# A new order of work on four engines, with the halves of the second FFN matrix made for experts 4 to 7 first

## The chip, the cores and the metric

The kernel runs on one core of a Trainium2 chip. The metric is the device time of one execution in microseconds (us). Four engines matter: TensorE (PE) multiplies and transposes, VectorE (DVE) and ScalarE (ACT) do the elementwise work and read PSUM, GpSimd (POOL) does elementwise work between tensors in SBUF. SyncE (SP) only issues transfers. Each engine takes its own list of instructions strictly in order, and waits on semaphores for the others.

## The reference: one decoder layer

x has 4 sequences of 256 tokens of 128 features, ctx the same. Cut to what matters:

```python
x = layernorm(x + attn(x))       # gated linear recurrence and a gated MLP, weights ternary, activations in 8 bits
x = layernorm(x + xattn(x, ctx)) # cross attention, keys and values are ctx, then @ W.T + b
x = layernorm(x + ffn(x))

def ffn(x):                      # 8 experts, hidden 512, the best 2 of 8 weighted
    weights = softmax over the 2 largest of (x @ Wr + br)
    h = gelu(x @ W1[e] + b1[e])
    return sum over e of weights[:, e] * (h @ W2[e] + b2[e])
```

All 8 experts are computed for all tokens.

## The kernel before

**Tiling.** A tile is 128 tokens, so there are 8. The part ahead of the FFN goes in two units: unit 0 is tiles 0 to 3, unit 1 is tiles 4 to 7. Unit 1's gated MLP and attention (in the lists: `gate0:1` to `x2_t:2`) lie inside the FFN of unit 0, to fill engines there.

**FFN items.** `ITEMS` lists 17 items: items 0 and 1 are expert 0 for two tiles each, 2 to 8 are experts 1 to 7 for tiles 0 to 3, 9 to 16 are experts 0 to 7 for tiles 4 to 7. Item n has four steps `fc1:n:c` (a slice of 128 hidden features: three fp16 products, L1641, L1642, L1646), four `gelu:n:c` on ACT (L883), and four `fc2:n:j`, one for each tile. Items 0 to 4 take the second product in fp32 (L1670). From item 5 on (`SPLIT_FROM`) it is split in fp16: `high:n:c` (h_hi, on DVE to item 8, L1299, and on ACT from item 9, L891), `low:n:c` (the rest, written in `wide`: L697 on POOL for three of four slices, L1306 on DVE), and three products for each pair (L1672, L1673, L1674). `combine:n` (DVE, L1324) adds a result to `acc`. There are two slots for hidden activations and two PSUM banks each for fc1 and fc2.

**Halves of the weights.** W1 and W2 lie in SBUF in fp32 (`w_sb`). For each pair of experts n (0 to 3), `whigh:m:n` on ACT (L756) makes the fp16 high half and `wlow:m:n` on DVE (L1018) the rest; m is 0 for W1 and 1 for W2. Their scales come from `gram`, `sum_w`, `total_w`, `root_w`, `scale_w`. fc1 needs W1's halves from the first item on, fc2 needs W2's only from item 5 (expert 4), and those of experts 0 to 3 only from item 9.

**What sets the order.** `ORDER` holds a word list for each engine, written out in full; `order_of` reads it and each engine runs the steps in that order. The wait counts are worked out beside it. Steps that the prediction names: `means`, `mean_w`, `round`, `turn_w` (ternary weights: absolute sum L941, L944, L946; its total L1398; scale L952, L957; rounding L728 on ACT and L974 on DVE); `in_q`, `out_q`, `mlp_q` (quantise on DVE L1070, transpose on PE L1436, move on ACT L768); `res` (residual, squares of it on ACT L763); `gate` and `zsq`; `softmax` (ACT L859), `turn` (PE L1583, moved by ACT L864), `attend` (PE L1593), `ln2` and `x2` (L1283, L1093); `x2_t` (ACT L871); `router` (PE L1538, DVE L1230). `warm:n` is n products of zeros on PE (L1625) that nothing reads. `gelu_table` is a load of ScalarE's function table (L898).

Of the kernel before, what the change touches and what calls it, by code (L numbers as in the profile page):

```python
# [151 lines left out]

def made_by(where, n, c):

    made = [where(m, d) for m in range(SPLIT_FROM, n + 1) for d in range(CHUNKS) if m < n or d <= c]
    return sum(made), len(made) - sum(made), made[-1]
# [12 lines left out]
        fc1:0:2 res:1 fc1:0:3 fc1:1:0 router:0 fc1:1:1 fc2:0:0 fc1:1:2 fc1:1:3 fc2:0:1 fc1:2:0 fc2:1:0 fc1:2:1
        turn_gates:0 fc1:2:2 fc1:2:3 bias2:0 fc2:1:1 fc1:3:0 fc1:3:1 fc2:2:0 fc2:2:1 mlp_q:1 fc2:2:2 gate0:1 gate1:1  # L170
        fc1:3:2 fc1:3:3 fc2:2:3 gate2:1 fc1:4:0 fc1:4:1 gate3:1 fc2:3:0 fc2:3:1 fc1:4:2 fc1:4:3 fc2:3:2 fc2:3:3
        fc2:4:0 z_q0:1 z_q1:1 z_q2:1 z_q3:1 fc1:5:0 fc1:5:1 down:2 fc1:5:2 fc2:4:1 fc1:5:3 fc1:6:0 fc2:4:2 fc2:4:3
        fc1:6:1 x1:2 fc1:6:2 fc1:6:3 scores:2 fc1:7:0 fc1:7:1 turn:2 fc2:5:0 attend:2 fc2:5:1 fc1:7:2 fc1:7:3
        fc2:5:2 fc1:8:0 fc2:5:3 fc1:8:1 fc1:8:2 x2:2 fc1:8:3 fc2:6:0 fc2:6:1 fc2:6:2 fc1:9:0 fc1:9:1 fc2:6:3 fc1:9:2
        fc1:9:3 fc2:7:0 fc2:7:1 fc1:10:0 router:1 fc2:7:2 fc1:10:1 fc1:10:2 fc2:7:3 fc1:10:3 fc1:11:0 fc2:8:0
        fc2:8:1 fc2:8:2 fc1:11:1 fc1:11:2 fc2:8:3 fc1:11:3 fc1:12:0 fc2:9:0 fc2:9:1 turn_gates:1 fc2:9:2 fc1:12:1
        fc2:9:3 fc1:12:2 fc1:12:3 bias2:1 fc2:10:0 fc1:13:0 fc2:10:1 fc1:13:1 fc2:10:2 fc2:10:3 fc1:13:2 fc1:13:3
        fc2:11:0 fc1:14:0 fc2:11:1 fc2:11:2 fc2:11:3 fc1:14:1 fc1:14:2 fc2:12:0 fc2:12:1 fc1:14:3 fc2:12:2 fc2:12:3
# [1547 lines left out]
```

## Time and profile before

| | |
|---|---|
| median of 3 runs | 176.7 us (176.66, 176.70, 177.38) |
| profiled execution: its time | 177.44 us |
| its span, first to last instruction | 175.6 us |
| mean granted TensorE clock | 0.996 of full speed |
| busy in the span: PE, ACT, DVE, POOL | 160.7, 134.1, 132.9, 71.1 us |

The profiled execution took 1.84 us more than its span, and 0.74 us more than the median. In a row of the timeline stand the start, the time from first to last end, engine, line, operation, tiles (output<-inputs), how many instructions were merged, and, where the engine had been idle, for how long and on whom it waited. PE's matmuls overlap, so one row's time is longer than its share: an fc1 product of 512 columns starts 0.22 us after the one ahead, an fp16 product of fc2 0.056 us.

### The profile page before, as it was taken

The numbers are of one execution on the slowest core, as the hardware profiler recorded it, in microseconds if no ns is written. First come the engines' busy times: TensorE is split into PE (matmuls) and PEld (weight loads), VectorE is DVE, ScalarE is ACT, GpSimd is POOL, SyncE is SP. The second block draws the span as 40 slices with busy tenths as digits, with TensorE's granted clock in tenths as the row PEclk, the third lists the DMA queues.
The fourth block names the chain that finished last, engine by engine and source line by source line (L and its number), as shares of the span: only waits on it lengthen the run. The fifth ranks groups of instructions, "written<-read, shape, count | busy, mean of one in ns | idle before, by whom it ended". The sixth has DMA issues, their size and how long they took to land.

```text
span 175.6 us, 4030 instructions
## 1 busy us (share of the span) xinstructions
PE 160.7 (92%) x1425; PEld 116.3 (66%) x1425; DVE 132.9 (76%) x433; ACT 134.1 (76%) x319; POOL 71.1 (40%) x76
## 2 busy tenths in 40 slices
...
DMA packets 11141, 7.17 MB, mean 41 GB/s; under 512 B 906, under 2 KB 10098, under 8 KB 11122
## 3 DMA queue, kind: packets, MB, share of 16 engines
q1 hardware_dynamic: 10162, 6.47, 12.6%
q10 hardware_dynamic: 960, 0.46, 1.0%
...
## 4 chain that ended last, share of the span: by engine, by line
PE 68%; DVE 16%; ACT 8%; issue 3%; DMA 3%; POOLq 0%; POOL 0%; DVEq 0%; ACTq 0%
PE Y L1670 8%; PE H L1641 8%; PE H L1646 8%; PE H L1642 8%; PE Y L1672 6%; PE Y L1674 6%; PE Y L1673 6%; ACT junk L763 3%; DMA xt<-in_x 3%; PE Y L1625 2%; PE B L1436 1%; PE A L1551 1%; DVE q_d L1070 1%; PE A L1593 1%; PE A L1538 1%
## 5 line engine op out<-in xcount | busy, mean ns | idle before, releaser
L883 ACT ACTIVATE hid<-H,b_T,w_in_scale 128x512 f32<-128x512 f32 (+1 forms) x64 | 46.9, 759 | 11.3 <-PE H L1646 9.1
L697 POOL TENSOR_TENSOR wide<-hid,h_hi 128x512 f16<-128x512 f32 x35 | 41.6, 1212 | 20.6 <-ACT h_hi L891 13.1
L1672 PE MATMUL Y<-w_hi,h_hi 128*128 128x128 f16 x176 | 30.8, 219 | 0.0
L1673 PE MATMUL Y<-w_lo,h_hi 128*128 128x128 f16 x176 | 30.8, 219 | 0.0
L1674 PE MATMUL Y<-w_hi,wide 128*128 128x128 f16 x176 | 30.8, 219 | 0.0
L1625 PE MATMUL Y<-idle 128*128 128x384 bf16 x140 | 28.2, 342 | 0.0
L1641 PE MATMUL H<-x_hi,w_hi 128*128 128x512 f16 (+1 forms) x64 | 23.9, 373 | 0.1
L1646 PE MATMUL H<-x_lo,w_hi 128*128 128x512 f16 (+1 forms) x64 | 23.8, 372 | 0.0
L1642 PE MATMUL H<-x_hi,w_lo 128*128 128x512 f16 (+1 forms) x64 | 23.8, 372 | 0.0
L1306 DVE TENSOR_TENSOR wide<-hid,h_hi 128x512 f16<-128x512 f32 x13 | 11.2, 865 | 13.0 <-ACT h_hi L891 13.0
L891 ACT ACTIVATE h_hi<-hid 128x512 f16<-128x512 f32 x32 | 18.6, 621 | 2.2 <-PE Y L1674 2.1
L1625 PEld LDWEIGHTS Y<-idle 128*128 128x128 bf16 x140 | 14.4, 106 | 8.8 <-issue 2.4
L1672 PEld LDWEIGHTS Y<-w_hi,h_hi 128*128 128x128 f16 x176 | 17.3, 98 | 2.7
L1673 PEld LDWEIGHTS Y<-w_lo,h_hi 128*128 128x128 f16 x176 | 17.2, 98 | 2.5
L1674 PEld LDWEIGHTS Y<-w_hi,wide 128*128 128x128 f16 x176 | 17.2, 98 | 0.0
L1670 PEld LDWEIGHTS Y<-w_sb,hid 128*128 128x128 f32 x128 | 15.6, 192 | 1.1 <-ACT hid L883 0.2
L1670 PE MATMUL Y<-w_sb,hid 128*128 128x128 f32 x128 | 16.2, 276 | 0.0
L1324 DVE SCALAR_TENSOR_TENSOR acc<-Y,gate_s,acc 128x128 f32<-128x128 f32 x44 | 12.3, 342 | 2.4 <-PE Y L1674 1.8
L1646 PEld LDWEIGHTS H<-x_lo,w_hi 128*128 128x128 f16 x64 | 6.3, 98 | 7.1
L650 POOL TENSOR_TENSOR rstd<-lnv,minus_half 128x2 f32<-128x2 f32 (+1 forms) x6 | 4.9, 818 | 14.6 <-DVE lnv L1088 14.6
L1018 DVE SCALAR_TENSOR_TENSOR w_lo<-w_sb,w_up,w_hi 128x1024 f16<-128x1024 f32 x8 | 10.0, 1281 | 0.0
L1641 PEld LDWEIGHTS H<-x_hi,w_hi 128*128 128x128 f16 x64 | 6.3, 99 | 4.1 <-ACT hid L883 1.2
...
## 6 DMA issues: line engine op xcount, KB each, us to landing
...
```

Source lines behind the costliest of these rows:

```text
L697: v.tensor_tensor(h_lo[:, n % 2, c, 0:cols], hid[:, n % 2, c, 0:cols], h_hi[:, n % 2, c, 0:cols], ALU.subtract).then_inc(h_lo_pool, 1)
L883: a.activation(hid[:, n % 2, c, 0:cols], fc1_bank(n, c)[:, 0:cols], ACT.Gelu, scale=w_in_scale[:, g, 0, l:l + 1], bias=b1_T[:, e * CHUNKS ...
L891: a.activation(h_hi[:, n % 2, c, 0:cols], hid[:, n % 2, c, 0:cols], ACT.Copy).then_inc(h_hi_act, 1)
L1324: v.scalar_tensor_tensor(acc[:, t, :], bank, gate[:, t, e:e + 1], acc[:, t, :], ALU.mult, ALU.add).then_inc(combined, 1)
L1625: t_.matmul(warm, idle[:, 0:P], idle[:, 0:3 * P], start=True, stop=True)
L1641: t_.matmul(bank, w_hi[0][:, e, cols], x_hi, start=True, stop=False)
L1642: t_.matmul(bank, w_lo[0][:, e, cols], x_hi, start=False, stop=False)
L1646: t_.matmul(bank, w_hi[0][:, e, cols], x_lo, start=False, stop=True).then_inc(fc1_done, 1)
L1670: last = t_.matmul(bank, hid[:, n % 2, c, cols], w_sb[1][:, e, rows], start=(c == 0), stop=(c == CHUNKS - 1))
L1672: t_.matmul(bank, h_hi[:, n % 2, c, cols], w_hi[1][:, e, rows], start=(c == 0), stop=False)
L1673: t_.matmul(bank, h_hi[:, n % 2, c, cols], w_lo[1][:, e, rows], start=False, stop=False)
L1674: last = t_.matmul(bank, h_lo[:, n % 2, c, cols], w_hi[1][:, e, rows], start=False, stop=(c == CHUNKS - 1))
```

## The change

In the code three places change: a table of the places in which W2's pairs are made, and the two waits that count them.

```diff
+SPLIT_PLACE = ((0, 1, 2, 3), (2, 3, 0, 1))
+def halves_made(m, n):
+    return SPLIT_PLACE[m][n] + 1
...
-                dve.wait_ge(w_hi_ready[m], n + 1)
+                dve.wait_ge(w_hi_ready[m], halves_made(m, n))
...
-                        pe.wait_ge(w_lo_ready[0], e // WLOAD + 1)
+                        pe.wait_ge(w_lo_ready[0], halves_made(0, e // WLOAD))
...
-                        pe.wait_ge(w_lo_ready[1], e // WLOAD + 1)
+                        pe.wait_ge(w_lo_ready[1], halves_made(1, e // WLOAD))
```

All four word lists are new. They hold the same steps as before, 203 on PE (its `warm` steps aside, they are the same too), 185 on ACT, 159 on DVE, 58 on POOL; the products of zeros are 137 in place of 140. Two lines of it, PE's beginning:

```diff
-        warm:13 means:0 warm:9 turn_w:0 means:1 warm:17 means:2 warm:5 in_q:0 in_deq:0 turn_w:1 warm:1 if:0 warm:7
+        warm:13 means:0 warm:8 means:1 warm:20 means:2 turn_w:0 warm:3 in_q:0 in_deq:0 warm:2 if:0 turn_w:1 warm:1
```

Line numbers of the changed kernel are 8 higher from there on. Three places, each as it stands before and after.

**The beginning on DVE.** Before, from the last of `mean_w:0` (omf_scale) to `means:2` (L944, L946); the second `means` had run ahead of this:

```order
L967 TENSOR_SCALAR omf_scale<-omf_bias 128x1
L974 TENSOR_SCALAR wraw<-wraw 128x128 x2
L1032 TENSOR_SCALAR peakq_in<-peak_in 128x4
L1041 TENSOR_SCALAR tail_in<-ssx_in 128x4
L1048 SCALAR_TENSOR_TENSOR var_in<-ssu_in,tail_in 128x4
L952 TENSOR_SCALAR wmean<-Y 128x2
L957 RECIPROCAL wscale<-wmean 128x2
L944 TENSOR_REDUCE wabs<-wraw 128x1
L946 TENSOR_REDUCE wabs<-wraw 128x1
```

DVE, the same place after the change:

```order
L975 TENSOR_SCALAR omf_scale<-omf_bias 128x1
L949 TENSOR_REDUCE wabs<-wraw 128x2
L960 TENSOR_SCALAR wmean<-Y 128x2
L965 RECIPROCAL wscale<-wmean 128x2
L982 TENSOR_SCALAR wraw<-wraw 128x128 x2
L1040 TENSOR_SCALAR peakq_in<-peak_in 128x4
L1049 TENSOR_SCALAR tail_in<-ssx_in 128x4
L1056 SCALAR_TENSOR_TENSOR var_in<-ssu_in,tail_in 128x4
L952 TENSOR_REDUCE wabs<-wraw 128x1
L954 TENSOR_REDUCE wabs<-wraw 128x1
```

`means:1` went behind `mean_w:0`, and `mean_w:1` ahead of the rounding of the first two matrices.

**The attention of unit 0 on ACT.** Before, from the move of the first turned probabilities (wide<-H0) to x2_hi; w1_hi and w2_hi are the high halves:

```order
L864 ACTIVATE wide<-H0 128x512
L756 ACTIVATE w2_hi<-w2_sb,w_up 128x1024
L859 ACTIVATE prob,prob_sum<-B0,negmax 128x256 x2
L864 ACTIVATE wide<-H1 128x512
L756 ACTIVATE w1_hi<-w1_sb,w_up 128x1024
L898 ACT_TABLE_LOAD
L898 ACTIVATE gelu_idle<-ones 128x1
L768 ACTIVATE qT_d<-B1 128x512
L868 ACTIVATE x2_hi<-H0 128x256
```

ACT, the same place after, to x2_t:0 (x1_T<-H0):

```order
L872 ACTIVATE wide<-H0 128x512
L764 ACTIVATE w2_hi<-w2_sb,w_up 128x1024
L867 ACTIVATE prob,prob_sum<-B0,negmax 128x256 x2
L906 ACT_TABLE_LOAD
L906 ACTIVATE gelu_idle<-ones 128x1
L872 ACTIVATE wide<-H1 128x512
L764 ACTIVATE w2_hi<-w2_sb,w_up 128x1024
L776 ACTIVATE qT_d<-B1 128x512
L876 ACTIVATE x2_hi<-H0 128x256
L764 ACTIVATE w2_hi<-w2_sb,w_up 128x1024
L879 ACTIVATE x1_T<-H0 128x256
```

The table load moved ahead of the second move (`turn:1`), and a pair of W2 stands between `x2:0` and `x2_t:0`, where none stood.

**The attention of unit 1 on PE.** Before, `attend:2` and the first products of `fc2:5:1` (12 in all, then `fc1:7:2`):

```order
L1593 MATMUL A1<-vw,wide 128x128 x4
L1593 MATMUL B1<-vw,wide 128x128 x4
L1672 MATMUL Y1<-w2_hi,h_hi 128x128
L1673 MATMUL Y1<-w2_lo,h_hi 128x128
L1674 MATMUL Y1<-w2_hi,wide 128x128
```

PE, the same place after:

```order
L1601 MATMUL A1<-vw,wide 128x128 x4
L1601 MATMUL B1<-vw,wide 128x128 x4
L1649 MATMUL H0<-x2_hi,w1_hi 128x512
L1650 MATMUL H0<-x2_hi,w1_lo 128x512
L1654 MATMUL H0<-x2_lo,w1_hi 128x512
L1649 MATMUL H1<-x2_hi,w1_hi 128x512
L1650 MATMUL H1<-x2_hi,w1_lo 128x512
L1654 MATMUL H1<-x2_lo,w1_hi 128x512
L1680 MATMUL Y1<-w2_hi,h_hi 128x128
```

`fc1:7:2` and `fc1:7:3` went ahead of `fc2:5:1`.

## Rows read from the trace of the kernel before

**Rows 1.** The page, part 1: busy us, share of the span, instructions.
```profile
PE 160.7 (92%) x1425; PEld 116.3 (66%) x1425; DVE 132.9 (76%) x433; ACT 134.1 (76%) x319; POOL 71.1 (40%) x76
```

**Rows 2.** Busy time by stretch: length, PE, PEld, DVE, ACT, POOL, PEclk, DMA.
```profile
69.00:100.00 31.00, 31.00 (x232) 24.46 (x231) 27.44 (x82) 26.22 (x59) 5.32 (x5) 1.00 0.01 1
125.00:166.00 41.00, 41.00 (x488) 30.93 (x486) 23.61 (x71) 36.23 (x61) 27.63 (x25) 1.00 0.03 9
```

**Rows 3.** Timeline, PE, 10 to 14 us.
```profile
10.96 2.92 PE L1625 MATMUL Y<-idle 128*128 128x384 bf16 x17
13.72 0.28 PE L1398 MATMUL Y<-wabs,ones 128*128 128x2 f32 x2
```

**Rows 4.** Timeline, DVE and POOL, 7 to 15 us.
```profile
7.93 0.15 DVE L952 TENSOR_SCALAR wmean<-Y 128x2 f32<-128x2 f32 x1
8.93 1.65 DVE L974 TENSOR_SCALAR wraw<-wraw 128x128 f32<-128x128 f32 x2
12.26 0.51 DVE L946 TENSOR_REDUCE wabs<-wraw 128x1 f32<-128x352 f32 x1
14.37 0.14 DVE L1056 SCALAR_TENSOR_TENSOR step_in<-root_in,peakq_in 128x4 f32<-128x4 f32 x1
9.24 1.26 POOL L657 TENSOR_TENSOR u<-xt,norm_w 128x512 f32<-128x512 f32 x1
```

**Rows 5.** Timeline, DVE, ACT and PE, 21 to 33 us.
```profile
29.13 0.16 DVE L1056 SCALAR_TENSOR_TENSOR step_out<-root_out,peakq_out 128x4 f32<-128x4 f32 x1 [1.12 <-POOL root_out L646]
31.03 0.60 ACT L768 ACTIVATE qT_d<-B 128x512 bf16<-128x512 f32 x1 [0.29 <-PE B L1436]
32.80 0.34 ACT L763 ACTIVATE junk<-res 128x128 bf16<-128x128 f32 x1
21.12 0.66 PE L1436 MATMUL A<-ident,q_d 128*128 128x128 f32 x4
```

**Rows 6.** Timeline, DVE, 43 to 47 us.
```profile
43.85 0.17 DVE L994 TENSOR_SCALAR w_power<-w_norm 128x4 int32<-128x4 int32 x1
46.79 0.15 DVE L1056 SCALAR_TENSOR_TENSOR step_z<-root_z,peakq_z 128x4 f32<-128x4 f32 x1
```

**Rows 7.** Timeline, ACT, 60 to 66 us.
```profile
60.12 0.20 ACT L859 ACTIVATION_READ_ACCUMULATOR prob<-B,negmax 128x1 f32 x1
60.85 0.60 ACT L864 ACTIVATE wide<-H 128x512 f32<-128x512 f32 x1 [0.53 <-PE H L1583]
61.34 1.14 ACT L756 ACTIVATE w_hi<-w_sb,w_up 128x1024 f16<-128x1024 f32 x1
62.50 1.28 ACT L898 ACT_TABLE_LOAD   x1
65.25 0.38 ACT L871 ACTIVATE x_T<-H 128x256 f32<-128x256 f32 x1 [0.49 <-DVE x_lo L1291]
```

**Rows 8.** Timeline, PE and ACT, 108 to 112 us.
```profile
109.37 1.06 PE L1593 MATMUL B<-vw,wide 128*128 128x128 f32 x8
108.52 1.28 ACT L883 ACT_TABLE_LOAD   x1
109.82 1.45 ACT L883 ACTIVATE hid<-H,b_T,w_in_scale 128x512 f32<-128x512 f32 x2
110.26 0.22 PE L1672 MATMUL Y<-w_hi,h_hi 128*128 128x128 f16 x1
```

**Rows 9.** Timeline, DVE and ACT, 92 to 125 us.
```profile
92.62 3.67 DVE L1018 SCALAR_TENSOR_TENSOR w_lo<-w_sb,w_up,w_hi 128x1024 f16<-128x1024 f32 x3
119.20 1.52 DVE L1306 TENSOR_TENSOR wide<-hid,h_hi 128x512 f16<-128x512 f32 x1
122.09 0.59 ACT L871 ACTIVATE x_T<-B 128x512 f32<-128x512 f32 x1
124.84 0.19 DVE L1230 TENSOR_TENSOR lg<-A,br_bc 128x32 f32<-128x32 f32 x1 [0.91 <-PE A L1538]
```

**Rows 10.** Timeline, PE, the last item's first product.
```profile
167.35 0.22 PE L1672 MATMUL A<-w_hi,h_hi 128*128 128x128 f16 x1 [0.60 <-DVE wide L1306]
```

More of the change, by code:

```diff
@@ L169 @@
[L169 to L178, printed above, removed]
@@ new lines @@
+        z_q1:0 z_q2:0 warm:1 down:0 o:1 z_q3:0 warm:5 down:1 sum_w:1 warm:1 x1:0 warm:1 scores:0 warm:5 x1:1 turn:0
+        scores:1 attend:0 warm:1 turn:1 warm:7 attend:1 out_q:1 x2:0 warm:2 fc1:0:0 fc1:0:1 warm:1 x2:1 fc1:0:2
+        res:1 fc1:0:3 fc1:1:0 fc1:1:1 router:0 fc2:0:0 fc1:1:2 fc1:1:3 fc2:0:1 fc1:2:0 fc1:2:1 fc2:1:0 turn_gates:0
+        fc1:2:2 fc1:2:3 bias2:0 fc2:1:1 fc1:3:0 fc1:3:1 fc2:2:0 fc1:3:2 fc1:3:3 mlp_q:1 fc2:2:1 gate0:1 gate1:1
+        fc2:2:2 fc1:4:0 gate2:1 fc2:2:3 gate3:1 fc1:4:1 fc2:3:0 fc2:3:1 fc1:4:2 fc1:4:3 fc2:3:2 fc2:3:3 fc1:5:0
@@ L197 @@
         high:16:0 high:16:1 gelu:16:2 gelu:16:3 high:16:2 high:16:3""",
     "DVE": """
-        in_u:0 means:0 in_peak:0 means:1 mean_w:0 round:0 in_var:0 mean_w:1 means:2 mean_w:2 in_q:0 round:1 round:2
-        in_peak:1 in_var:1 if:0 in_deq:0 in_q:1 swish:0 scan:0 gain:0 if:1 o:0 out_peak:0 in_deq:1 out_var:0 out_q:0
-        key_masks res:0 mlp_peak:0 mlp_var:0 gram:0 vw:0 mlp_q:0 vw:1 total_w:0 swish:1 gate0:0 gate1:0 zsq0:0
-        zsq1:0 gate2:0 gate3:0 scale_w:0 zsq3:0 zsq2:0 z_var:0 gram:1 z_inv:0 quant_z:0 scan:1 gain:1 down:0 o:1
@@ L203 @@
-        x1:0 total_w:1 down:1 out_peak:1 scores:0 x1:1 scale_w:1 wlow:0:0 turn:0 out_var:1 scores:1 ln2:0 turn:1
-        out_q:1 x2:0 ln2:1 x2_lo:0 x2:1 x2_lo:1 res:1 router:0 wlow:1:0 weigh:0 mlp_peak:1 mlp_var:1 scale_gates:0
-        wlow:0:1 bias2:0 combine:0 combine:1 mlp_q:1 wlow:1:1 wlow:0:2 gate0:1 zsq0:1 gate1:1 zsq1:1 gate2:1 gate3:1
-        zsq2:1 zsq3:1 z_var:1 combine:2 z_inv:1 quant_z:1 wlow:1:2 wlow:1:3 wlow:0:3 down:2 combine:3 x1:2 high:5:0
-        high:5:1 combine:4 high:5:2 scores:2 high:5:3 high:6:0 low:5:3 high:6:1 high:6:2 turn:2 ln2:2 high:6:3 x2:2
@@ L208 @@
[L208 to L211 removed]
+        in_u:0 means:0 in_peak:0 mean_w:0 means:1 mean_w:1 round:0 in_var:0 means:2 mean_w:2 in_q:0 in_deq:0
@@ new lines @@
+        in_peak:1 round:1 round:2 in_var:1 if:0 in_q:1 swish:0 scan:0 gain:0 o:0 out_peak:0 in_deq:1 out_var:0
+        gram:0 out_q:0 key_masks total_w:0 res:0 mlp_peak:0 scale_w:0 mlp_var:0 vw:0 if:1 mlp_q:0 vw:1 swish:1
+        gate0:0 gate1:0 zsq0:0 zsq1:0 gate2:0 gate3:0 zsq3:0 zsq2:0 z_var:0 gram:1 z_inv:0 quant_z:0 scan:1 gain:1
+        down:0 o:1 x1:0 total_w:1 down:1 out_peak:1 scores:0 x1:1 scale_w:1 out_var:1 wlow:0:0 scores:1 turn:0 ln2:0
+        turn:1 out_q:1 x2:0 ln2:1 x2_lo:0 x2:1 x2_lo:1 res:1 router:0 wlow:1:2 weigh:0 mlp_peak:1 mlp_var:1 wlow:0:1
@@ new lines @@
+        bias2:0 combine:0 wlow:1:3 mlp_q:1 combine:1 wlow:0:2 gate0:1 gate1:1 gate2:1 zsq1:1 gate3:1 scale_gates:0
+        zsq3:1 zsq2:1 zsq0:1 z_var:1 combine:2 z_inv:1 quant_z:1 wlow:1:0 wlow:0:3 wlow:1:1 down:2 combine:3 x1:2
+        high:5:0 high:5:1 combine:4 high:5:2 scores:2 high:5:3 high:6:0 low:5:3 high:6:1 high:6:2 turn:2 ln2:2
+        high:6:3 low:6:3 x2:2 high:7:0 high:7:1 x2_lo:2 combine:5 high:7:2 high:7:3 router:1 low:7:3 high:8:0
+        high:8:1 high:8:2 combine:6 high:8:3 low:8:3 combine:7 low:9:3 weigh:1 scale_gates:1 combine:8 final:0
```

55 lines of the change are left out of this document (29 added, 26 removed).

## The prediction, made before the changed kernel was run

> **What bounds the kernel now.** I read the page's busy times first, then busy time by stretch, then the timelines of the four engines side by side. The page has PE busy for 160.7 of 175.6 us [rows 1], but a third of its beginning is products of zeros, so that share says little. The table by stretch says more: from 69 to 100 us and from 125 to 166 us PE is busy for every microsecond, at a granted clock of 1.00, while ACT is busy for 36.23 of the last 41 us and DVE and POOL are far below [rows 2]. So the kernel has two parts. Up to about 69 us a chain runs through all four engines, one step after another, and PE only fills in. From 69 us on PE is the bound: its list holds the same products before and after, so its length is fixed but for waits. At the end PE waits once, for DVE's last low half, and starts the last item at 167.35 us [rows 10]; behind it comes a fixed tail on DVE and POOL and the store. The time is thus the start of the FFN, plus fixed work, plus PE's waits in it, plus the tail.
>
> **The named part, W2's halves.** In the kernel before, the last three of all pairs are made on DVE from 92.62 us for 3.67 us, so until 96.29 us, W2's pair for experts 4 and 5 among the first of them. The first product that reads it is that of item 5, and PE does that just ahead of `attend:2`, whose second half starts at 109.37 us [rows 8, 9]. There are over 10 us of slack, and the later pairs are needed later still. Eight pairs of halves on each engine remain eight, so the new order of experts is worth 0. Its use is only that it lets a pair be made elsewhere. All that can move the time is the new word lists.
>
> **Part 1, the beginning: 1.1 us earlier.** PE has 17 products of zeros that start at 10.96 us and end when `means:2` starts, 13.72 us: 2.76 us, or 0.162 each [rows 3]. DVE had given `means:2` its sums at 12.77 us (12.26 + 0.51), so the zeros held PE 0.95 us too long, and `in_q:0` on DVE began only at 14.37 us [rows 4]. In the new order `mean_w:0` comes ahead of `means:1` on DVE. It took 7.93 to 8.93 us [rows 4] and can start some 0.3 earlier, since a sum of 0.33 no longer stands ahead of it; the second sum then ends near 9.0, PE's `means:1` is done near 9.3, and 20 zeros at 0.162 end at 12.5 us. DVE: the rounding of two matrices is held by POOL as before, to 10.50 (9.24 + 1.26), and ends at 10.8 instead of 10.58 (8.93 + 1.65) [rows 4]; the variance (0.35) and the sums of the two MLP matrices (about 1.35, the second of them the row at 12.26) follow, to 12.5. `means:2` runs at 12.6 in place of 13.72, and `in_q:0` starts at 13.3 in place of 14.37: 1.07 us won.
>
> What the row shows of the hold: two roundings that want about 0.27 each take 1.65 us together and end 0.08 after POOL's product does [rows 4]. Whether the small instructions of `mean_w:1`, now under the same product of POOL, are held too, no row shows. If not, the gain is 1.07; if all are, everything behind them starts at 10.50 and the gain is 0.6. I take 1.07, because a total and its scale (L952, L957) are of 2 columns and one reads PSUM. The Trainium skill, "SBUF — State Buffer", section "SBUF: two separate sides", says that the port pair shared by VectorE and GpSimd is an exclusive lock, taken by GpSimd instructions and by VectorE's in a two-port mode or with two SBUF inputs. By that rule the trace's rounding is held, which agrees with 1.65 us, and L952 is not held; the sum by it is the 1.07, and by the widest reading of it the 0.6.
>
> **Part 2, to the first MLP: 0.5 of it is kept.** Until `out_q:0` each step of the chain follows the one before, some with less in the way (`if:1` left DVE ahead of `o:0`), but `gram:0` (1.3 us) now stands on DVE while POOL takes its root. I carry 0.93 at DVE's 29.13 us and 0.95 at ACT's move of `out_q:0`, 31.03 us [rows 5]. Then ACT's list has a trap. Before, ACT turned to the squares of `res:0` at 32.80, which is 1.17 us after the end of that move at 31.63 [rows 5]. Now `in_q:1` is moved by ACT ahead of the squares, and PE transposes it only behind `res:0`. The path from the end of the move is `res:0` on PE (0.3), four transposes 0.66 and a move of about 0.6 [rows 5], with handoffs 1.6 us, so 0.4 to 0.45 are lost. 0.95 less 0.4 leaves 0.5 to 0.55 at the MLP's first quantisation.
>
> **Part 3, the gated MLP and unit 0's attention: 0.6 more.** `scale_w:0`, five small instructions from 43.85 us and 0.49 long, stood between the last gate and the last two peaks on DVE, ahead of everything; and `gram:1` (1.3 us) held `z_inv` to 46.79 although its root was in [rows 6]. In the new list `scale_w:0` has run long before. I take 0.49, and about 0.1 more because the first square of the gates starts sooner on ACT. With 0.5 of part 2 that makes 1.1 us at the softmax, whose second part then ends at 59.2 in place of 60.32 (60.12 + 0.20) [rows 7].
>
> **Part 4, the table load ahead of `turn:1`: most of it is lost on one path, little on the other.** Before, ACT waited 0.53 us for PE and moved `turn:1` at 60.85; the load of 1.28 came behind, at 62.50, after a pair of W1 (1.14) [rows 7]. Now the load and its idle use (1.4 together) stand ahead of the move: 59.2 + 1.4 = 60.5 for the move, 0.35 earlier than before, not 1.1. `attend:1` gets 0.35. DVE's `ln2:1` had waited longer for its own turn than for `attend:1`, by about 0.5, so it gets 0.85. On ACT what comes behind is free of the load, but a pair of W2 (about 1.05 without overlap) stands between `x2:0` and `x2_t:0`. `x2:0` ends near 63.45, the pair near 64.5, and `x2_t:0` starts there in place of 65.25 [rows 7]: 0.75 us earlier. PE cannot start `fc1:0:1` sooner, and the rest of the first items hangs on it. **The FFN starts 0.75 us earlier.** If part 1 gave only 0.6, the same walk ends at 0.3.
>
> **Part 5, PE's waits in the FFN: 0.5 later.** Before, PE had none [rows 2]. The one that I can see in the new list is behind `attend:2`. ACT loads gelu's table at 108.52 for 1.28 and starts `gelu:7:0` at 109.82, about 0.76 long; `fc1:7:2` needs its end, 110.58. PE leaves `attend:2` at 110.26 and had `fc2:5:1` to do (0.67) [rows 8]. Now `fc1:7:2` stands there first, so PE waits until 110.65, 0.4 us. Both sides move with the chain through the softmax, so the wait stays whatever the start. `gate2:1` is also 0.65 nearer to `gate0:1` in PE's list than before, and I take 0.1 for that. The other steps that moved in the FFN find their data ready by 0.2 us or more when PE's list is laid along the rows; each is priced 0, hidden under PE's own products, and could be up to 0.5 without its cover. The final stretch is in nearly the same order on every engine: PE's wait ahead of 167.35 and the tail stay [rows 10].
>
> **The sum.** -0.75 + 0.4 + 0.1 = -0.25 us, on the profiled 177.44: 177.2 us. The median of the runs is 0.74 below the profiled execution, so 176.7 - 0.25 = **176.45 us**. About 0.5%, 0.9 us, is what a measurement of this kernel can tell from no change.
>
> **The rivals.**
> - *What I forecast*, most of the gain refunded, 0.55: 176.45, with 175.8 to 177.2 from the two bounds of part 1 and from 0.1 to 1.0 of waits.
> - *The refund does not come*, 0.20. `fc1:7:2` finds its activation because ACT's chain comes out ahead of PE there, and the pair of W2 ahead of `x2_t:0` costs nothing. Then 0.75 to 1.1 us are kept: 175.6 to 175.95. For it: ACT is idle for 0.5 us and more several times in that stretch. Against: the chain from the first `gelu:6` through both table loads is back to back on ACT.
> - *The start brings nothing*, 0.12. The gain of part 1 is held by POOL and what is left goes in ACT's `in_q:1` and table load: start 0 to 0.2 earlier, waits 0.5, so 177.0 to 177.2, within the bound.
> - *Slower: DVE waits for unit 1's router*, 0.13. Before, DVE made `low:7:3` at 119.20 and `high:8` behind it, and took the router's result at 124.84 [rows 9]. Now `router:1` stands ahead of `low:7:3` in DVE's list. `fc2:7:0` needs `low:7:3`, and `high:8`, `low:8` queue behind. If PE gives the router's result by 120.4, as its place two steps earlier and ACT's `x2_t:2` ahead of `gelu:9:0` let me expect, `low:7:3` ends at 122 and PE wants it at 122.8: free. It decides from about 121.2 on, and each microsecond later is a microsecond. If ACT's `x2_t:2` stayed at its 122.09 us [rows 9] it would cost 2.5, so 177.6 to 179.
>
> That the named change does nothing by itself is part of all four.
>
> **Range and chances.** The forecast's own range is 175.8 to 177.2. Reaching to the fast rival (175.6) and into the slow one gives 175.4 to 177.9 for 8 in 10. Faster than 175.8: the second rival and a little of the first, 0.22. Slower than 177.6: the fourth and a little for waits that I did not find, 0.15. Within: 0.63.
>
> **What the changed kernel's profile would show.** PE's `means:2` near 12.6 and DVE's `in_q:0` near 13.3, not 14.37. ACT's squares of `res:0` near 32.2, waiting for its `in_q:1`. `z_inv` near 45.7. On ACT the table load right behind the second softmax, and `turn:1` near 60.5. `fc2:0:0`, the first product on line 1670's step, 0.75 earlier than in the trace of before. One wait of PE for ACT's `hid` of about 0.4 behind `attend:2`. The last item's start near 167.1. I am wrong if `in_q:0` starts after 13.9, if PE's waits in the FFN add up to more than 1 us or less than 0.2, or if the granted clock falls anywhere below 1.00 in PE's new pauses of up to 0.5 us in the beginning, which no row of before shows.

## The result, and the profile after

The changed kernel takes 177.38 us (median of 12 runs, 176.97 to 178.20), the kernel before 176.68 beside it (median of 12, 175.93 to 177.38). The ratio is 1.0052, 95% interval 1.0033 to 1.0072: it is slower by 0.5%, which is 0.70 us between the two medians and 0.92 by the ratio, where I had forecast 0.25 us faster. The time lies inside the range of 175.4 to 177.9, but the forecast was no measurable difference, and there is one. The profiled execution took 178.20 us, the longest of the 12 and 0.82 over their median; its span is 176.4.

PE is as busy as before, and the share says as little. Columns of the second view: length, PE, PEld, DVE, ACT, POOL, PEclk, DMA. The third view is the kernel before from 100 to 125 us, which [rows 2] leave out.

```profile
PE 160.8 (91%) x1422; PEld 116.2 (66%) x1422; DVE 135.2 (77%) x433; ACT 134.0 (76%) x319; POOL 74.3 (42%) x76
```
```profile
69.00:100.00 31.00, 31.00 (x233) 24.76 (x233) 26.91 (x82) 25.84 (x60) 6.16 (x5) 1.00 0.01 1
100.00:125.00 25.00, 24.79 (x218) 17.32 (x217) 19.61 (x62) 19.29 (x33) 14.77 (x13) 1.00 0.01 1
125.00:167.00 42.00, 42.00 (x508) 32.11 (x507) 27.19 (x67) 37.12 (x62) 30.51 (x26) 1.00 0.03 8
```
```profile
100.00:125.00 25.00, 24.98 (x234) 18.21 (x234) 20.06 (x56) 19.41 (x32) 16.11 (x13) 1.00 0.01 1
```

**The beginning** (answers to [rows 3, 4]). Timeline of DVE, of POOL and of PE. `in_q:0` starts at 14.09 us, 0.28 before its 14.37, where I wanted 1.07. The roundings run free (0.34), but the small operation behind them takes 1.25 us, to the end of POOL's product, and the sums for `means:2` (L952, L954) start only at 11.90. PE's 20 zeros end ahead of them. The chain had been late before that: the 13 zeros ahead of `means:0` took 4.37 us, and `means:0` ran at 7.54, 0.82 after DVE had its sums ready (6.30 + 0.42).

```profile
10.12 0.34 DVE L982 TENSOR_SCALAR wraw<-wraw 128x128 f32<-128x128 f32 x2
10.38 1.25 DVE L1040 TENSOR_SCALAR peakq_in<-peak_in 128x4 f32<-128x4 f32 x1
11.90 0.95 DVE L952 TENSOR_REDUCE wabs<-wraw 128x1 f32<-128x768 f32 x1
14.09 0.14 DVE L1064 SCALAR_TENSOR_TENSOR step_in<-root_in,peakq_in 128x4 f32<-128x4 f32 x1
```
```profile
10.34 1.27 POOL L665 TENSOR_TENSOR u<-xt,norm_w 128x512 f32<-128x512 f32 x1
```
```profile
3.38 4.37 PE L1633 MATMUL Y<-idle 128*128 128x384 bf16 x13
7.54 0.37 PE L1406 MATMUL Y<-wabs,ones 128*128 128x2 f32 x2
13.33 0.38 PE L1406 MATMUL Y<-wabs,ones 128*128 128x2 f32 x2 [0.25 <-DVE wabs L954]
```

**To the MLP** (answers to [rows 5]): DVE's `step_out` at 28.97 (29.13), the move of `out_q:0` at 30.86 (31.03). ACT moves `in_q:1` first and turns to the squares of `res:0` 0.08 later than before.

```profile
28.97 0.15 DVE L1064 SCALAR_TENSOR_TENSOR step_out<-root_out,peakq_out 128x4 f32<-128x4 f32 x1
```
```profile
32.39 0.60 ACT L776 ACTIVATE qT_d<-A 128x512 bf16<-128x512 f32 x1 [0.44 <-PE A L1444]
32.88 0.30 ACT L771 ACTIVATE junk<-res 128x128 bf16<-128x128 f32 x1
```

**The attention of unit 0 on ACT** (answers to [rows 7]): the load stands at 60.02, `turn:1` moves at 61.43 (before 60.85, forecast 60.5), and the pair of W2 holds `x2_t:0` to 65.48 (before 65.25, forecast 64.5).

```profile
60.02 1.28 ACT L906 ACT_TABLE_LOAD   x1
61.43 0.58 ACT L872 ACTIVATE wide<-H 128x512 f32<-128x512 f32 x1
64.45 1.15 ACT L764 ACTIVATE w_hi<-w_sb,w_up 128x1024 f16<-128x1024 f32 x1
65.48 0.38 ACT L879 ACTIVATE x_T<-H 128x256 f32<-128x256 f32 x1
```

**PE's waits in the FFN** (answers to [rows 8, 10]). Behind `attend:2` PE waits for ACT's `hid`, and the last item starts at 168.06 in place of 167.35. From the last product ahead (109.68 and seven more at 0.11, so 110.46) to 110.93 is 0.47, of which 0.36 is wait.

```profile
109.68 1.06 PE L1601 MATMUL B<-vw,wide 128*128 128x128 f32 x8
110.93 0.39 PE L1649 MATMUL H<-x_hi,w_hi 128*128 128x512 f16 x1 [0.20 <-ACT hid L891]
168.06 0.22 PE L1680 MATMUL A<-w_hi,h_hi 128*128 128x128 f16 x1 [0.60 <-DVE wide L1314]
```

**Where the time went, by stretches.** Behind `step_out` these stretches repeat to 0.02 us from kernel to kernel wherever the lists are the same. The one to `step_out` does so too, but for e2 below, with 15.18 in place of 14.76; `in_q:0` itself moves from run to run. So behind `step_out` differences of starts read off the timelines say more than a median does. "Softmax" is the first row of unit 0 on ACT's softmax line (L859 before), which is its table load, "its end" the start of the last row of unit 0 on that line, fc2 the first product on L1670's step, "last" the first product of the last item.

| us | in_q:0 | to step_out | to step_mlp | to step_z | to softmax | to its end | to fc2 | to last |
|---|---|---|---|---|---|---|---|---|
| before | 14.37 | 14.76 | 8.19 | 9.47 | 7.07 | 6.26 | 9.11 | 98.12 |
| after | 14.09 | 14.88 | 8.26 | 9.23 | 6.92 | 6.42 | 9.58 | 98.68 |
| difference | -0.28 | +0.12 | +0.07 | -0.24 | -0.15 | +0.16 | +0.47 | +0.56 |

The sum is +0.71, which is 168.06 against 167.35; the tail is 8.3 us in both.

### The profile page after: what moved, and what is told of

Same layout as the page of the kernel before. It is cut to its first block, busy times and chain, and to the rows that moved or that the text cites. A ratio compares the mean times of both kernels' runs of the same rounds, so it can differ in the third digit from the quotient of the medians.

```text
span 176.4 us, 4024 instructions
## 1 busy us (share of the span) xinstructions
PE 160.8 (91%) x1422; PEld 116.2 (66%) x1422; DVE 135.2 (77%) x433; ACT 134.0 (76%) x319; POOL 74.3 (42%) x76
## 4 chain that ended last, share of the span: by engine, by line
PE 66%; DVE 14%; ACT 13%; issue 3%; POOL 1%; POOLq 0%; DVEq 0%; ACTq 0%
PE Y L1678 8%; PE H L1649 8%; PE H L1654 8%; PE H L1650 8%; PE Y L1680 6%; PE Y L1682 5%; PE Y L1681 5%; PE Y L1633 2%; ACT junk L771 2%; PE B L1444 1%; ACT qT_d L776 1%; PE A L1559 1%; PE Y L1620 1%; PE B L1470 1%; PE H L1538 1%
## 5 line engine op out<-in xcount | busy, mean ns | idle before, releaser
L705 POOL TENSOR_TENSOR wide<-hid,h_hi 128x512 f16<-128x512 f32 x35 | 42.9, 1245 | 19.7 <-ACT h_hi L899 10.7
L1633 PEld LDWEIGHTS Y<-idle 128*128 128x128 bf16 x137 | 14.2, 106 | 8.6 <-issue 2.4
L1314 DVE TENSOR_TENSOR wide<-hid,h_hi 128x512 f16<-128x512 f32 x13 | 12.1, 937 | 10.1 <-ACT h_hi L899 10.0
## 6 DMA issues: line engine op xcount, KB each, us to landing
wraw<-in_L_attn_w_down SPq DMA_DIRECT2D x1, 176.0 KB, 6.5
```

Source lines behind the costliest of these rows:

```text
L705: v.tensor_tensor(h_lo[:, n % 2, c, 0:cols], hid[:, n % 2, c, 0:cols], h_hi[:, n % 2, c, 0:cols], ALU.subtract).then_inc(h_lo_pool, 1)
L1633: t_.matmul(warm, idle[:, 0:P], idle[:, 0:3 * P], start=True, stop=True)
```

## The experiments

The kernel before ran beside every one, and its median was 176.35 to 177.26 us from batch to batch, so read the ratios. Changes are in the word lists unless shown otherwise. Every experiment has 12 runs, e11 has 6. The stretch values quoted are differences of starts in each run's own trace, and an experiment's line numbers are up to 8 higher or 1 lower than those of before.

### First batch: which part of the lists

**e1**, before plus the named change alone:

```diff
 ACT
-... whigh:0:0 whigh:1:0 quant_z:0 ... o:1 whigh:0:1 out_var:1 ... turn:0 whigh:1:1 softmax:1 turn:1 whigh:0:2
+... whigh:0:0 whigh:0:1 quant_z:0 ... o:1 out_var:1 ... turn:0 whigh:1:2 softmax:1 turn:1 whigh:1:3
-gelu:2:2 gelu:2:3 whigh:1:2 whigh:1:3 whigh:0:3
+gelu:2:2 whigh:0:2 gelu:2:3 whigh:1:0 whigh:1:1 whigh:0:3
```

> The kernel before with the named change alone: W2's pairs made in the order 4-5, 6-7, 0-1, 2-3. Since the scales of experts 4 to 7 come only after the second group's norm, the early place of W2's first pair on ACT goes to a pair of W1, the place behind it stays empty, and a pair of W1 is made in the FFN instead. Nothing else moves. Theory (all of the loss is in the new word lists elsewhere): 176.7 us, within 0.2 of before. Rival (the named change itself costs, since ACT has one pair more to make inside the FFN, 1.1 us of it): 177.2 to 177.8, with a wait of PE for hid between 75 and 90 us.

176.71 us, ratio 1.0015 (0.9991 to 1.0040): no difference that can be told. But its parts are not zero. The stretch to the softmax is 6.92 (before 7.07), since ACT's place behind `o:1` is empty, and the FFN is 98.59 (98.12), since ACT makes a pair more there: three in a row, and PE waits for the move of `mlp_q:1`.

```profile
76.47 3.21 ACT L763 ACTIVATE w_hi<-w_sb,w_up 128x1024 f16<-128x1024 f32 x3
```
```profile
81.54 0.32 PE L1523 MATMUL A<-gate_T,qT_d 128*128 128x352 bf16 x1 [0.31 <-ACT qT_d L775]
```

**e2**, the old lists up to `fc2:0:0`, the new ones behind; **e3**, the reverse.

> Word lists of before up to the first product of item 0's fc2, those of the changed kernel from there on (W2's pairs keep the old order of experts). Theory (the FFN's two waits are the larger part of the loss): PE's first fc2 product where it was before, 69.2 us; then the waits at gate2:1 (0.12) and behind attend:2 (0.36) and the rest as in the changed kernel: 177.1 to 177.25 us, 0.5 over before. Rival (the loss is made in the beginning): 176.7.

> The changed kernel's word lists up to the first product of item 0's fc2, those of before from there on (W2's pairs in the new order of experts). Theory: the FFN starts 0.15 us later than before (69.38 against 69.23) and loses nothing in it, so 176.8 to 176.95 us. With the run above the two excesses add up to the changed kernel's 0.7 to 0.9. Rival (the FFN start is where the loss is): 177.3. Forecast as it stood in the prediction (start 0.75 earlier): 175.95.

e2: 176.85 us, 1.0028 (1.0004 to 1.0052), FFN stretch 98.68. e3: 176.89 us, 1.0020 (1.0000 to 1.0039), FFN stretch 98.11, and its stretches ahead of it are those of the changed kernel, 9.58 the last. The loss is in both halves, 0.56 in the FFN and about 0.4 ahead of it, and they add up. e2's stretch to `step_out` is an exception, and no part of that loss: 15.18, though its lists there are those of before. POOL's product held its `var_in` for 1.21 us at 9.65, so ACT came to the squares of unit 1 and to `round:2` late, and moved `in_q:0` 2.55 us after DVE's `step_in`, not 1.79 as in e6 below.

**e4**, one step of PE put back:

```diff
-attend:2 fc1:7:2 fc1:7:3 fc2:5:1 fc1:8:0 fc2:5:2
+attend:2 fc2:5:1 fc1:7:2 fc1:7:3 fc1:8:0 fc2:5:2
```

> The changed kernel with one step of PE put back: fc2:5:1 ahead of fc1:7:2 and fc1:7:3, behind attend:2. Theory: the wait of 0.36 us for gelu:7:0 is covered again, PE runs without a pause from 110.5 to 112 us, and the time is 0.36 below the changed kernel, 177.0 us. Rival (the wait is off the path, because a later wait for ACT takes it back, the chain of activations through the two table loads being back to back): 177.35.

177.46 us, 1.0047 (1.0023 to 1.0071); FFN stretch 98.74. My theory missed: the wait behind `attend:2` is gone, and one of 0.47 stands ahead of `fc1:8:0` instead. Three slices of fc1 now follow each other, ACT takes about 0.7 us for each activation and has only two banks to empty. e3, which has before's whole order there (`fc2:5:2` too ahead of `fc1:8:0`), has neither. PE, and ACT, of e4:

```profile
111.53 0.38 PE L1653 MATMUL H<-x_lo,w_hi 128*128 128x512 f16 x1
112.22 0.38 PE L1648 MATMUL H<-x_hi,w_hi 128*128 128x512 f16 x1 [0.31 <-ACT hid L890]
```
```profile
109.34 1.44 ACT L890 ACTIVATE hid<-H,b_T,w_in_scale 128x512 f32<-128x512 f32 x2
111.30 1.45 ACT L890 ACTIVATE hid<-H,b_T,w_in_scale 128x512 f32<-128x512 f32 x2 [0.52 <-PE H L1653]
```

These traces brought what I had not looked for. e1 and e2 have before's beginning word for word, and their `in_q:0` stands at 13.35 and 13.22, not at 14.37. In e1 POOL's product came late (its g_norm_w landed at 10.07) and the roundings took 0.57 us in place of 1.65; DVE then waited for w_gate.

```profile
8.43 0.57 DVE L981 TENSOR_SCALAR wraw<-wraw 128x128 f32<-128x128 f32 x2
11.16 0.95 DVE L951 TENSOR_REDUCE wabs<-wraw 128x1 f32<-128x768 f32 x1 [1.25 <-DMA wraw<-in_L_attn_w_gate]
```

New theory: [rows 4] caught one collision of POOL's product with the roundings, which most executions don't have. (e2 had another, with `var_in`; it left `in_q:0` early and cost 0.43 at `step_out`.)

### Second batch: the collision, and the table load

**e5** and **e7** tie POOL's product to the end of `mean_w:0`, in the kernel before and in the changed one, and move POOL's `gw_half`, with its wait for g_norm_w, from ahead of the product to behind it; **e6** puts the product behind the root.

```diff
 e5, e7:
-            pool.wait_ge(norm_loaded[1], 16)
-            n = step.mark(v.tensor_scalar(gw_half[:], norm_w[:, 1, :], 0.5, None, ALU.mult))
-            pool.wait_ge(pool_step, n)
...
+                        pool.wait_ge(omf_set, 1)
                         v.tensor_tensor(u[k][:], xu[k], every_tile(norm_w[:, 0, :], PT[k]), ALU.mult).then_inc(u_pool["in"], 1)
+                        pool.wait_ge(norm_loaded[1], 16)
+                        n = step.mark(v.tensor_scalar(gw_half[:], norm_w[:, 1, :], 0.5, None, ALU.mult))
+                        pool.wait_ge(pool_step, n)
 e6, POOL:
-in_u:1 in_var:0
+in_var:0 in_u:1
```

> The kernel before, with POOL's product for unit 1 (u, 1.27 us) tied to the end of mean_w:0 on DVE, so that it always runs beside the roundings of the first two ternary matrices (gw_half's load is waited for behind it and not ahead). Theory (the 13.72 us of means:2 in the trace of before was one collision of that product with the roundings, in one execution; then turn_w:0, means:1 and the 17 zeros all shift): roundings 1.5 to 1.7 us, in_q:0 at 1.0 us behind where it stands without the collision (14.2 to 14.4 against 13.2 to 13.4), time 177.2 to 177.5, 0.7 to 0.9 over before's median. Rival (the zeros hold means:2 in every execution, as the prediction took it): as before, 176.5.

> The kernel before, with POOL's root of in_var:0 ahead of its product for unit 1. The product then starts near 10.5 us in every execution, behind roundings, variance and mean_w:1. Theory: roundings 0.57 us in every execution, PE's 17 zeros start near 9.4, w_gate's landing (11.0 to 11.2) sets means:2 at 12.5 and in_q:0 at 13.3; the time is the lower part of before's runs, 176.2 to 176.4, and the spread of the runs is under 1 us (before: 175.6 to 177.6). Rival (the spread has another cause, such as the landing of x): the same median and spread as before, 176.5.

> The changed kernel with the same tie of POOL's product to the end of mean_w:0. Theory: its beginning does not care, since roundings are no longer ahead of means:1 and w_gate's landing sets means:2; in_q:0 at 13.1 to 13.5, time as the changed kernel, 177.2 to 177.5. Against the kernel before with the same tie it is then level or up to 0.3 faster, that is, the gain that the prediction read is there if and only if the collision is. Rival (small SBUF operations of mean_w:1 are held under the product and all behind them shifts): in_q:0 at 13.8 or later, 177.9.

e5: 177.07 us (176.90 to 177.73), 1.0033 (1.0011 to 1.0055). e6: 176.17 us (175.93 to 176.49), 0.9976 (0.9955 to 0.9997). e7: 177.30 us (176.98 to 177.86), 1.0035 (1.0011 to 1.0059). The kernel before ran 35 times beside them: 26 runs lie from 175.71 to 176.74 and 9 from 177.21 to 177.52, none between (in the first batch's 35 the groups run together). With the product always late the upper group is gone, with the product always in the way the lower one is. How many runs fall in the upper group differs from batch to batch: 7 of 23 (177.42 and up) beside the third, none of 17 beside e12. DVE, POOL and PE of e5, then of e6:

```profile
8.53 1.57 DVE L974 TENSOR_SCALAR wraw<-wraw 128x128 f32<-128x128 f32 x2
13.89 0.14 DVE L1056 SCALAR_TENSOR_TENSOR step_in<-root_in,peakq_in 128x4 f32<-128x4 f32 x1
```
```profile
8.76 1.26 POOL L654 TENSOR_TENSOR u<-xt,norm_w 128x512 f32<-128x512 f32 x1 [5.61 <-DVE omf_scale L967]
```
```profile
10.47 2.92 PE L1625 MATMUL Y<-idle 128*128 128x384 bf16 x17
```
```profile
9.00 0.52 DVE L973 TENSOR_SCALAR wraw<-wraw 128x128 f32<-128x128 f32 x2
11.19 0.51 DVE L945 TENSOR_REDUCE wabs<-wraw 128x1 f32<-128x352 f32 x1
13.30 0.14 DVE L1055 SCALAR_TENSOR_TENSOR step_in<-root_in,peakq_in 128x4 f32<-128x4 f32 x1
```
```profile
9.89 2.92 PE L1624 MATMUL Y<-idle 128*128 128x384 bf16 x17
12.64 0.28 PE L1397 MATMUL Y<-wabs,ones 128*128 128x2 f32 x2
```

In e5 the zeros start at 10.47, behind `turn_w:0` and `means:1`, which wait for the roundings. That is the whole path of [rows 3]. I expected `in_q:0` at 14.2 or later and got 13.89; x landed 0.6 us earlier than in the trace of before (DVE's first operation on it starts at 5.44 against 6.01). e7 shows the roundings held too (1.04 us), but behind `mean_w:1`, and `in_q:0` at 13.25. By these starts the new beginning is 0.64 faster than the forced collision (13.89 to 13.25) and level with the free one (13.30). But x landed at 5.44 in e5, 5.72 in e7 and 5.95 in e6. Counted from there `in_q:0` takes 8.45, 7.53 and 7.35 us: 0.92 faster than with the collision, 0.18 slower than without. The medians agree: e7 is 0.23 over e5 and 1.13 over e6, while from `in_q:0` to the last item it takes 154.01 us against 152.98 and 153.00. That leaves 0.80 faster and 0.12 slower for the beginning. The forecast's gain is there only when the collision is.

**e8**, the changed kernel with `turn:1` ahead of the load:

```diff
-gelu_table turn:1 whigh:1:3
+turn:1 gelu_table whigh:1:3
```

> The changed kernel with turn:1 ahead of gelu's table load on ACT, as before. Theory (from the end of the second softmax to the first fc2 product the changed kernel takes 9.58 us against 9.11, because the move of turn:1 and with it attend:1, ln2:1 and x2:1 wait for the load): that stretch is 9.1 to 9.3 again, and the time 0.3 to 0.45 under the changed kernel, 176.95 to 177.1. Rival (the pair of W2 between x2:0 and x2_t:0 alone makes the stretch long): the stretch stays 9.5 to 9.6 and the time 177.4.

177.46 us, 1.0074 (1.0044 to 1.0105): no gain. `turn:1` moves 0.53 behind the softmax again, yet the stretch to fc2 is 9.46 in place of 9.58; ACT's pair holds `x2_t:0`. Three of its 12 runs, at 178.65 to 178.97, have a mean granted clock of 0.984 or 0.985, where the other nine have 0.990 or more, and they pull the ratio up; no trace shows where the clock fell in them.

```profile
64.14 1.15 ACT L763 ACTIVATE w_hi<-w_sb,w_up 128x1024 f16<-128x1024 f32 x1
65.18 0.38 ACT L878 ACTIVATE x_T<-H 128x256 f32<-128x256 f32 x1
```

### Third batch: the pair, the zeros, the first quantisation

```diff
 e9, after, ACT:
-x2:0 whigh:1:0 x2_t:0 ... whigh:0:2 gelu:2:3
+x2:0 x2_t:0 ... whigh:0:2 gelu:2:3 whigh:1:0
 e10, e6 with, PE:
-means:1 warm:17 means:2
+means:1 warm:10 means:2
 e11, before with e6's POOL list, DVE (the other lists to match):
-round:0 in_var:0 mean_w:1 means:2 mean_w:2 in_q:0 round:1 round:2 in_peak:1 in_var:1 if:0
+in_var:0 mean_w:1 round:0 in_q:0 round:1 means:2 mean_w:2 if:0 ...
```

> The changed kernel with W2's pair (whigh:1:0, 1.15 us on ACT) taken from between x2:0 and x2_t:0 and made behind gelu:2:3 instead, inside the FFN; the table load stays ahead of turn:1. Theory: ACT's x2_t:0 then waits for DVE's x_lo only and starts near 0.4 to 0.55 us sooner, so that the stretch from the end of the second softmax to the first fc2 product is 9.1 to 9.2 us in place of 9.58, and the time is 0.4 under the changed kernel, 176.9 to 177.0; unless the pair now makes PE wait inside the FFN, which would show as a wait for hid between 76 and 84 us and give it back. Rival (the late turn:1 alone keeps the stretch long): 9.5 and 177.35.

> The kernel before with POOL's root ahead of its product (as in the run e6) and 10 products of zeros in place of 17 ahead of means:2. In e6 DVE gave means:2 its sums at 11.7 us and the zeros kept PE to 12.64. Theory: means:2 runs as soon as the sums are there, 0.3 to 0.9 us sooner depending on when w_gate lands, in_q:0 at 12.4 to 13.0, time 175.5 to 175.9, 0.3 to 0.6 under e6. Rival (the zeros keep the clock up and the shorter run of them costs it, so that the granted clock in the page's first slices falls below 0.9): no gain or a loss.

> The kernel before with the first quantisation no longer behind the sums of the MLP's matrices. DVE: in_var:0, mean_w:1, round:0, in_q:0, round:1, and only then means:2 and mean_w:2; POOL: the root ahead of the product; ACT and PE: in_q:0 and in_deq:0 ahead of round:2 and means:2; unit 1's in_q, if and g go into later gaps. Theory: in_q:0 starts at the end of the first root, 10.3 to 11.2 us in place of 13.3, DVE's first gate product (line of uf) near 15 in place of 17.1, and the time is 1.2 to 2.3 us below before, 174.2 to 175.3, if unit 1's steps find gaps. Rival (unit 1's steps and key_masks, pushed back, fall onto the chain between the residual and the MLP): 175.5 to 176.5.

e9: 177.76 us, 1.0058 (1.0038 to 1.0078). The stretch to fc2 is 9.47, 0.11 less again, and the pair in the FFN costs the wait that I had named (FFN stretch 99.20):

```profile
79.49 0.39 PE L1648 MATMUL H<-x_hi,w_hi 128*128 128x512 f16 x1 [0.31 <-ACT hid L890]
```

e10: 175.99 us, **0.9954 (0.9929 to 0.9978)**, the fastest version, ahead of both kernels. `means:2` runs at 11.90 in place of 12.64 and the clock holds. Of the 0.64 at `in_q:0` 0.20 is left at `step_out` (27.85 against 28.05), because ACT then sets the pace: the squares of unit 1 and the 1.59 us of `round:2` stand ahead of its move of `in_q:0`.

```profile
11.90 0.38 PE L1397 MATMUL Y<-wabs,ones 128*128 128x2 f32 x2
```

e11: 179.79 us, 1.0168 (1.0126 to 1.0210), a plain miss against 174.2 to 175.3. `in_q:0` did start at 10.98, but under POOL's product, which held its first operation 1.22 us; then `if:1` on DVE, ahead of `res:0`, waited 1.99 for its inputs, and the granted clock fell to 0.7 in the page's slice from 22 to 27 us.

```profile
10.98 1.22 DVE L1055 SCALAR_TENSOR_TENSOR step_in<-root_in,peakq_in 128x4 f32<-128x4 f32 x1 [0.80 <-POOL root_in L645]
31.67 0.69 DVE L1120 TENSOR_TENSOR wide<-B,deq_bc 128x512 f32<-128x512 f32 x1 [1.99 <-remote]
```

### Last three: the entry of the FFN, and a fall of the clock

**e12** joins the changed kernel's lists up to the attention (with e6's POOL order, 12 zeros in place of 20 ahead of `means:2`, and a pair of W2 behind `z_q3:0`) to before's lists from there, with W2's pairs in the old order. **e13** is the changed kernel with e8's and e9's edits together. **e14** is e12 with more zeros on PE and nothing else:

```diff
-warm:5 down:1 sum_w:1 warm:1 x1:0 warm:1 scores:0
+warm:8 down:1 sum_w:1 warm:2 x1:0 warm:6 scores:0
```

> What the runs so far say is good, together: the changed kernel's lists up to unit 0's attention (scale_w:0 early, the first square of the gates ahead of gate2), POOL's root ahead of its product, 12 zeros in place of 20 ahead of means:2; the pairs of halves in their old order, with a pair of W2 in the old gap behind z_q3; from unit 0's attention on the lists of before (turn:1 ahead of the table load, no pair between x2:0 and x2_t:0, fc2:5:1 ahead of fc1:7:2). W2's pairs keep the old order of experts. Theory, by stretches: from step_mlp to step_z 9.2 us (before 9.47), from step_z to the softmax 7.05, to the end of the second softmax 6.26, from there to the first fc2 product 9.11 (changed kernel 9.58), FFN to the start of the last item 98.12 (changed kernel 98.68); in_q:0 at 12.4 to 12.9. Time 175.7 to 175.95, 0.1 to 0.3 below the run with the late product and fewer zeros, 0.4 to 0.5% below before. Rival (the entry of the FFN is long for another reason of the changed lists): that stretch over 9.3 and the time 176.2 or more.

> The changed kernel with both changes of e8 and e9: turn:1 ahead of the table load, and W2's pair out of the gap between x2:0 and x2_t:0. Each alone took only 0.11 us off the stretch from the end of the second softmax to the first fc2 product (9.47 against 9.58; before 9.11). Theory (two chains of the same length, one through turn:1, attend:1, ln2:1 and x2_lo, one through ACT's pair, so that only both together pay): 9.1 us for that stretch, and the pair inside the FFN still costs its 0.5 of a wait, so 177.3 to 177.5. Rival (a third step, such as wlow:0:0 ahead of turn:0 on DVE, sets the stretch): 9.4 or more.

> The run e12 with PE's products of zeros alone changed, around unit 0's attention: 8 in place of 5 ahead of down:1, 2 in place of 1 ahead of x1:0, 6 in place of 1 ahead of scores:0. In e12 the granted clock was 0.50 from 54 to 56 us, behind pauses of PE of 0.47 and 0.84, and the softmax stretch took 7.32 us in place of 6.26. Theory (those pauses let the clock fall to its lower level, and that is the 1.1 us that e12 lacks): clock 1.00 from 50 to 60 us, stretch to the end of the second softmax 6.26, to the first fc2 product 9.11, time 176.0 to 176.4. Rival (the clock fell for another reason): as e12, 177.2.

e12: 177.24 us, 1.0050 (1.0030 to 1.0071). e13: 177.57 us, 1.0015 (0.9994 to 1.0036). e14: 177.22 us, 1.0007 (0.9986 to 1.0028). The kernel before had a median of 177.26 beside e13 and e14, 17 of its 23 runs at 177.04 or more, so their ratios are not to be set against those of the other batches.

e13 settles the entry. The stretch to fc2 is 9.01 us, 0.57 less than in the changed kernel, where each edit alone gave 0.11. Two chains end together at `fc1:0:1`; with both short, ACT waits for DVE's `x_lo` as it did before:

```profile
64.82 0.38 ACT L878 ACTIVATE x_T<-H 128x256 f32<-128x256 f32 x1 [0.49 <-DVE x_lo L1298]
```

e14 settles e12's trace, not its median. Busy time by stretch of e12 and then of e14:

```profile
52.00:54.00 2.00, 1.16 (x5) 0.77 (x6) 1.90 (x10) 1.98 (x11) 1.23 (x2) 0.88 0.00 0
54.00:56.00 2.00, 2.00 (x7) 1.10 (x7) 0.43 (x2) 0.75 (x1) 0.48 (x1) 0.50 0.00 0
```
```profile
52.00:54.00 2.00, 1.96 (x12) 1.18 (x12) 1.90 (x10) 1.98 (x11) 1.15 (x2) 1.00 0.00 0
54.00:56.00 2.00, 1.77 (x11) 0.93 (x9) 1.48 (x5) 1.22 (x3) 0.55 (x1) 1.00 0.04 8
```

With the clock at 0.50, which is the 1.2 GHz level, e12's pair of fp32 products of `scores:0` takes 1.06 us and its softmax stretch 7.32; with the pauses filled, 0.60 and 6.26. But that execution took 178.02 us, and it is one of few. Of e12's 12 runs two have a mean granted clock of 0.981 (178.02 and 178.28); the other ten have 0.990 or more, as all of e14's, and the medians are the same (177.24 and 177.22, in different batches). My expectation for e14, 176.0 to 176.4, missed: the fall of the clock is not what e12's median lacks. What both still lack is ahead of that. To `step_out` they take 16.05 us in place of 14.88, since in the new ACT list the squares of unit 1 wait for the late product ahead of `in_q:0`'s move, and from `step_z` to the softmax 7.46 and 7.45 in place of before's 7.07. PE's `scores:0` in e12, then in e14:

```profile
53.69 1.06 PE L1575 MATMUL A<-ctx_T,x_T 128*128 128x256 f32 x2
```
```profile
53.70 0.60 PE L1575 MATMUL A<-ctx_T,x_T 128*128 128x256 f32 x2
```

## Why the prediction was wrong

**Part 1 is the step that failed: its -1.07, bound 0.6.** It put `in_q:0` at 13.3 in place of 14.37. The 13.3 was near the mark: four of the seven traces with the new beginning have 13.05 to 13.35 (e3, e4, e7, e9). The 14.37 was the mistake. Traces with before's beginning and no held roundings have 13.22 to 13.35 too (e1, e2, e6). The trace of before is one execution, 0.74 us over the median; I wrote that down, subtracted it from the total, and then still took my largest gain from rows of the stretch in which that execution was late. The row that should have warned stood in my own group: two roundings of 1.65 us that want 0.27 each. I asked what the new order does under that collision, not how often there is one. The answer is in 9 of 35 runs in the upper group of one batch, worth 0.90 us in the medians (e5 against e6). That each of those 9 runs was a collision is inferred from e5 and e6, since only profiled runs show it.

Counted from the landing of x, which moves by 1 us between traces (5.32 to 6.35), `in_q:0` takes 8.36 and 8.45 us with the roundings held in before's order (before, e5), 7.35 to 7.82 otherwise (e6, e2, e1), and 7.39 to 7.90 in six of the seven traces of the new one; in e8 (13.90) and e13 (13.99) x landed at 6.00 and 6.35. My 13.3 is 7.29 on this count. So against the collision the new order brings 0.5 to 1.1 of my 1.07, and without it nothing.

**The -0.28 of the profiled pair is the difference of two late executions.** The seventh trace is that of the changed kernel, with 8.54 us. e4 has its lists in this stretch, x landing at the same 5.55, and the same hold of 1.25 us, and its `in_q:0` stands at 13.35. What differs is PE's 13 zeros:

```profile
3.39 3.32 PE L1632 MATMUL Y<-idle 128*128 128x384 bf16 x13
6.78 0.38 PE L1405 MATMUL Y<-wabs,ones 128*128 128x2 f32 x2
```

In the changed kernel's trace they follow each other every 0.32 us to the end and take 4.37; in e4 every 0.32 at first and every 0.16 later, 3.32. The granted clock reads 1.00 in both. `means:0` comes 0.76 later, and `in_q:0` 0.74. The new order feels this because DVE no longer has `means:1` to do ahead of `mean_w:0`; in e6, with before's order and 4.32 us for the zeros, DVE goes from `means:1` to `mean_w:0` without a wait. I had `mean_w:0` some 0.3 earlier than 7.93, and it began at 7.95 (e4: 7.23). Why the spacing halves earlier in one execution than in another stays open.

The bounds asked about the hold itself were off too. `mean_w:1` under the product is not held (e7: two operations of 0.16 and 0.17 at 9.34 and 9.54, inside a product from 9.06 to 10.32). But behind it peakq_in was held for 1.25 (after) and var_in for 1.22 (e3), and those stand ahead of the sums for `means:2`. The Trainium skill, "SBUF — State Buffer", section "SBUF: two separate sides", has the loser of the shared pair wait for the whole instruction of the other. The trace agrees (10.38 + 1.25 = 11.63, and the product ends at 10.34 + 1.27 = 11.61). I had applied it to the operations that I had moved and not to those that the move left behind them. But it is not what makes the 14.09: e4 has the same hold and 13.35.

**Part 2**: 0.12 to 0.14 lost up to `step_out`, measured +0.12. The trap on ACT is there, the squares come 0.08 later though the move of `out_q:0` came 0.17 sooner, and the variance (var_mlp, at 35.35 against 35.31) lost 0.20 by it. But 0.13 came back behind it, since `gram:0` no longer stands on DVE between the variance and the step. 0.07 is left where I charged 0.4 to 0.45.

**Part 3**: 0.6 won, measured 0.24 up to `step_z` (half of the `scale_w:0` part went again: the last gate came 6.17 us behind `step_mlp` in place of 6.04, and the peaks 0.12 later behind it), and 0.15 more from the empty place on ACT behind `o:1`, which I had not priced (e1 shows it alone). Then 0.16 was lost up to the softmax's end, not priced either: on DVE `out_var:1`, with an idle stretch of 0.20 in it, moved ahead of `wlow:0:0` and the second maximum. e14, with before's lists there, has the 6.26 again; no run moves that step alone. 0.23 in all.

**Part 4**: 0.35 lost, measured 0.47, by the mechanism foretold: load ahead of `turn:1`, pair ahead of `x2_t:0`. e8, e9 and e13 show that each of them alone costs nearly the same (e8 with the pair alone 9.46, e9 with the load alone 9.47, e13 with neither 9.01).

So behind `in_q:0` my losses and gains up to the FFN came to +0.32, and measured +0.43; three sizes were off, and two of them cancelled.

**Part 5**: +0.5, measured +0.56. The wait behind `attend:2` was 0.4 forecast, 0.36 measured; at `gate2:1` 0.1 and 0.12. The last item, the tail and a clock of 1.00 were as foretold. The slow rival did not come: DVE took the router's result at 121.00 and made `low:7:3` at 121.85, and PE did not wait.

**The named change** was priced 0 and measured 1.0015 (0.9991 to 1.0040), but as -0.15 and +0.47 by stretches, and not for lack of effect: with the scales of experts 4 to 7 late, it pushes one of ACT's pairs over the FFN's start. The changed kernel pays for that with the pair ahead of `x2_t:0`.

In one line: -0.28 + 0.43 + 0.56 = +0.71, forecast -1.07 + 0.32 + 0.50 = -0.25. Of the 0.96 between them 0.79 is part 1. That +0.71 meets the 0.70 between the medians is partly luck, since both traces were late. Without either accident the start brings about nothing and the sum is 0.99; now and then the kernel before has its collision, which takes some of that back. The measured ratio allows 0.58 to 1.27 us.

The rival nearest to the truth was the third, that the start brings nothing; its 177.0 to 177.2 had the FFN start 0 to 0.2 earlier, where the trace has it 0.15 later (69.38 against 69.23). That 177.38 lies inside the wide range is luck too: it is above the forecast's own 177.2, and the range went beyond that only for the slow rival, which did not come.
